# One group of picks less in tile 6 and none in tile 7 of an embedding and interaction kernel, with GpSimd gathering those fields

## The chip, the cores and the metric

The kernel runs on one core of a Trainium2 chip. The metric is the device time of one execution in microseconds (us). The median of three executions of the kernel before is 433.8 us, the lowest 433.0 and the highest 434.97.

## The reference

1024 samples, 39 embedding fields, 16 numbers per embedding. Each field has its own table, of 1000 to 125000 rows. The rows that the ids name are looked up, pass through two compressed interaction layers (CIN), and then through a small dense network:

```python
e = jnp.stack([tbl_0[ids[:, 0]], ..., tbl_38[ids[:, 38]]], axis=1)   # [1024, 39, 16]
...
for W in weights:                                                    # W0: 1521 x 128, W1: 4992 x 128
    mi = Xi.shape[1]
    z = jnp.einsum('bmd,bnd->bdmn', X0, Xi)
    z = z.reshape(z.shape[0], z.shape[1], M0 * mi)
    Xi = jnp.einsum('bdp,po->bod', z, W)
    res.append(Xi)
...
h = jnp.concatenate([z, dense_ctx], axis=1)
h = jnp.maximum(h @ W_top1 + b_top1, 0.0)
h = jnp.maximum(h @ W_top2 + b_top2, 0.0)
y = h @ W_top3
```

All is computed in float32.

## The kernel before

The batch is cut into 8 tiles of 128 samples (`t` from 0 to 7), and each tile into 4 chunks (`q` from 0 to 3); `(t, q)` names a chunk and `c = 4t + q` counts them. A chunk has 6 steps `s`. Every engine has its own instruction list, which it works off in order, and semaphores join the lists. The fields are sorted so that 18 fields with small tables (1000 or 1250 rows) come first.

**How a tile's rows come into SBUF.** `rows_sb` holds two tiles (even, odd), samples on the partitions. A field's rows arrive in one of two ways, and `LOOKED_UP[t]` (line 63) says how many of the first fields of tile `t` take the first:

- Picks, in groups of three fields. SP loads the ids spread over the partitions (`next_hot_ids`, 323), ScalarE takes their distance (`far`, 588), VectorE compares it (`small_hot`, 408), TensorE multiplies the result, which is one-hot, with a table that is kept in SBUF (`pick_next` and `pick_blocks`, L903; three products into one PSUM bank), and VectorE chooses one row of ten out of each block (`small_select`, 417, four instructions, the last a reduce, L441).
- Gathers. GpSimd issues one indirect DMA (L392) for each further field, from field `looked_up(t)` to 38. It goes tile by tile. Ahead of each tile it waits until the tile two before has been turned, since the rows of the two share a place.

**What happens with them.** In `repeat(t + 1)` (465), at step (3, 0) of tile `t`, VectorE waits for all picks and all gathers of tile `t + 1` and copies the rows twice more beside themselves (L471, L473). TensorE turns them so that fields lie on the partitions (`turn_s` and `turn_rows`, L745), at steps (2, 3) and (2, 4) of tile `t`; ScalarE copies the result to `s_sb` (L629); SP loads shifted copies of it into `a_sb` and `b_sb` (L287, L292). VectorE multiplies these (`product`, L506, six for each chunk), and TensorE multiplies the products with the weights (`weigh`, L778), which is most of its work. It has in between: left-over products (L796), `turn_x` (L807), the pair sums of the second layer (L820), its weights (`sum_x2`, L837), and the dense layers of the tile before (L851, L852, L861, L870).

**What sets the order around the change.** VectorE works about one chunk ahead of TensorE: a product of chunk `c` waits only for TensorE's step in chunk `c - 2`. So VectorE's repeat in chunk (t, 3) comes before TensorE's turn in chunk (t, 2). The picks of tile `t + 1` are issued at steps (1, 2) and (1, 3) of tile `t` (`PICK_AT`, two groups for tiles 3 to 7, three for tile 2), and their selects on VectorE stand behind step (2, 5) (`SELECT_AT`). In the loop over the chunks the lists of TensorE and VectorE have, cut to these lines:

```python
# TensorE, chunk(t, q), in step s
if (q, s) in PICK_AT and selected_by_chunks(t + 1, PICK_AT.index((q, s))):
    pick_next(t + 1, PICK_AT.index((q, s)))
if (q, s) in TURN_AT[t > 0]:
    turn_s(t + 1, TURN_AT[t > 0].index((q, s)))
# VectorE, chunk(t, q), in step s
if (q, s) == REPEAT_AT:
    repeat(t + 1)
```

The waits with which tile `t`'s rows are met: `repeat` waits on `gathered[u]` for `all_gathered(t)`, and `turn_s` waits on `rows_repeated` for `2 * (t + 1) + 1`.

Of the kernel before, what the change touches and what calls it, by code (L numbers as in the profile page):

```python
# [35 lines left out]
TILES = BATCH // TILE  # L36
# [23 lines left out]
Z_SLOTS = 2 * STEPS  # L60


LOOKED_UP = [18, 18, 9, 6, 6, 6, 6, 6]
PICKED_FIRST, PICKED_NEXT = 2, 2
HOT = max(LOOKED_UP[2:])

# [11 lines left out]
HOT_AT = (0, 3)  # L78
# [21 lines left out]
def build(nc, ctx_t, ids, small_ids, hot_ids, tables, w0_mn, w0_nm, w1, wt1, wt1_rest, wt2, bt2, wt3,  # L100
# [6 lines left out]
    banks = small // PER_BANK  # L107
    assert small == banks * PER_BANK == LOOKED_UP[0] == LOOKED_UP[1]
    lines = [table.shape[0] // BLOCK for table in tables[:small]]

    with ExitStack() as ctx:
# [64 lines left out]
        def small_table(f):  # L176

            return hot_tables[0:lines[f], f, :] if f < HOT else rest_tables[0:lines[f], f - HOT, :]
# [68 lines left out]
        def wait(engine, semaphore, value):  # L247

            if value > 0:
                engine.wait_ge(semaphore, value)  # L250

        def looked_up(t):

            return LOOKED_UP[t]

# [4 lines left out]
        def selected_by_chunks(t, k):  # L260

            return picked_first(t) + k < looked_up(t) // PER_BANK
# [22 lines left out]
        def load_turned(queue, t, q, n, j):  # L285

            queue.dma_start(a_sb[j * FIELDS:(j + 1) * FIELDS, q % 2, n, :],  # L287
                            rows_of_x(t, q, TURNS[j] + FORWARD[n], FIELDS)).then_inc(a_in[q % 2][n], 16)
# [9 lines left out]
        @block.sync  # L298
        def _(sp):
            by_sample = ids.rearrange("(t p) f -> p t f", p=TILE)  # L300

            def first_small_ids(t):

                sp.dma_start(small_ids_sb[:, :], small_ids[t:t + 1, :].to_broadcast([128, small * TILE])
                             ).then_inc(small_ids_in, 16)

            sp.dma_start(ids_sb[:, 0, :], by_sample[:, 0, :]).then_inc(first_ids_in, 16)
            first_small_ids(0)
            sp.dma_start(consts_sb[:, :], consts).then_inc(consts_in, 16)
            for f in range(small):  # L310
                sp.dma_start(small_table(f)[:, 0:BLOCK * DIM], tables[f].rearrange("(p h) d -> p (h d)", h=BLOCK)
                             ).then_inc(small_in[f // PER_BANK], 16)
            sp.dma_start(wt1_ctx[:, :], wt1_rest).then_inc(ctx_in, 16)
            sp.dma_start(ctx_sb[:, :], ctx_t).then_inc(ctx_in, 16)
            sp.wait_ge(far_ready, 1)
            first_small_ids(1)
            sp.dma_start(ids_sb[:, 1:, :], by_sample[:, 1:, :]).then_inc(ids_in, 16)
            sp.dma_start(ident_sb[:, :], ident).then_inc(ident_in, 16)
            for weights, dst in ((w0_mn, w0_sb), (w0_nm, w0_other)):
                sp.dma_start(dst[:, :, :], weights.rearrange("(t p) o -> p t o", p=128)).then_inc(w0_in, 16)  # L320
            sp.dma_start(bt2_sb[:, :], bt2).then_inc(bias_in, 16)

            def next_hot_ids(t):

                size = looked_up(t) * TILE
                wait(sp, far_ready, t)
                sp.dma_start(hot_ids_sb[:, 0:size], hot_ids[t - 2:t - 1, 0:size].to_broadcast([128, size])
                             ).then_inc(hot_ids_in, 16)

            def chunk(t, q):  # L330

                c = CHUNKS * t + q
                if c > 1 and q != 1:
                    load_extra(c - 1)
                if q == 0:
                    sp.wait_ge(s_ready, 4 * (t + 1))
                wait(sp, z_ready, 1 if c == 1 else STEPS * (c - 1))
                for j in range(len(TURNS)):
                    if c or j == 2:
                        load_turned(sp, t, q, 0, j)  # L340
                for shift in SHIFTS[1:]:
                    if c or shift != FIRST_BY_ACT:
                        load_shifted(sp, t, q, shift)
                if c and q == 0:
                    load_extra(c)
                for j in range(len(TURNS)):
                    if c >= CHUNKS or c == j == 0:
                        load_turned(sp, t, q, 1, j)

            def load_extra(c):  # L350

                sp.wait_ge(near_ready, c + 1)
                wait(sp, w0_done, STEPS * (c - 1))
                slots = slice(c % 2 * STEPS, (c % 2 + 1) * STEPS)
                sp.dma_start(z_sb[STACK:, slots, :],
                             near_sb[LEFT:, :]).then_inc(extra_in[c % 2], 16)

            def sum_weights(k):

                m = slice(W1_PARTS[k], W1_PARTS[k + 1])  # L360
                sp.dma_start(w1_sb[:, m, :], w1.rearrange("(m n) o -> n m o", n=OUT)[:, m, :]).then_inc(w1_in[k], 16)

            def top_weights():

                sp.dma_start(wt1_sb[:, :, :], wt1.rearrange("(c p) h -> p c h", p=128)).then_inc(top_in, 16)
                sp.dma_start(wt2_sb[:, :, :], wt2.rearrange("(c p) h -> p c h", p=128)).then_inc(top_in, 16)
                sp.dma_start(wt3_sb[:, :], wt3).then_inc(top_in, 16)

            sum_weights(0)
            for t, q in every_chunk:  # L370
                chunk(t, q)
                if (t, q) in W1_AT:
                    sum_weights(1 + W1_AT.index((t, q)))
                if (t, q) == (0, 3):
                    top_weights()
                if (t, q) == (0, 3) or t and q == 2 and t + 2 < TILES:
                    next_hot_ids(t + 2)
            load_extra(CHUNKS * TILES - 1)
            sp.wait_ge(last_y_ready, 1)
            sp.dma_start(out, y_sb[:, :, :].rearrange("p j b -> p (j b)")).then_inc(stored, 16)  # L380
            sp.wait_ge(stored, 16)
# [15 lines left out]
        def _(dve):  # L397
# [128 lines left out]
            def chunk(t, q):  # L526

                c = CHUNKS * t + q
                if c >= 3:
                    keep_x1g(c - 2)  # L530
                near_products(t, q)
                for s in range(STEPS):
                    product(t, q, s)
                    if s == DIAGONAL_AT and q % 2:
                        diagonals(c - 1)
                    if (q, s) == ADD_AT and t >= 2:
                        add_context(t - 2)
                    if t + 1 < TILES:
                        if (q, s) == HOT_AT and t:
                            small_hot(t + 1)  # L540
                        if t == 0 and (q, s) in NEXT_SELECT_AT:
                            k = PICKED_FIRST + NEXT_SELECT_AT.index((q, s))
                            small_select(1, k, next_banks[k])
                        for k in range(PARTS):
                            if (q, s) == SELECT_AT[k] and selected_by_chunks(t + 1, k):
                                small_select(t + 1, picked_first(t + 1) + k, wide[k])
                        if (q, s) == REPEAT_AT:
                            repeat(t + 1)
# [38 lines left out]
        def _(act):  # L587
# [93 lines left out]
            def chunk(t, q):  # L681
                c = CHUNKS * t + q
                if c + 1 < CHUNKS:
                    wait(act, z_ready, STEPS * c if c else 3)
                    for j in range(len(TURNS)):
                        load_turned(act, 0, c + 1, 1, j)
                if c == 0:
                    squares(0, 1)
                    return
                if c == 1:  # L690
                    first_x1g()
                keep_sums(c, 0, 2)
                if q == 0 and t >= 2:
                    keep_h1(t - 2)
                keep_sums(c, 2, PARTS)
                if q == 0 and t >= 2:
                    keep_h2(t - 2)
                if q == 1 and t >= 2:
                    keep_y(t - 2)
                if q == 2 and t + 1 < TILES:  # L700
                    for n in range(4):
                        keep_s(t + 1, n)
                if q == 3 and t + 2 < TILES:
                    far(t + 2)
                if c + 1 < CHUNKS * TILES:
                    squares(*divmod(c + 1, CHUNKS))
                if t >= 1 and q == (2 if t == TILES - 1 else 3):
                    keep_z2(t - 1)
# [358 lines left out]
```

## Time and profile before

| | us |
|---|---|
| median of 3 executions | 433.8 |
| the profiled execution | 430.35 |
| its span, first to last instruction | 428.5 |

The granted clock of TensorE is 0.972 of full over the span. One execution was profiled; times in its trace count from the start of the span. PE is TensorE's matmul, PEld its weight load, DVE VectorE, ACT ScalarE, POOL GpSimd, SP SyncE. A float32 product of the program stands in the trace as two MATMUL records. In a row of a timeline the square brackets behind the work hold the engine's idle time ahead of it and what ended it.

### The profile page before, as it was taken

Reading aid. Unit: us, or ns where it says so; the run is one execution under the profiler, and the core shown is the slowest. Engines: PE = TensorE matmul, PEld = TensorE weight load, DVE = VectorE, ACT = ScalarE, POOL = GpSimd, SP = SyncE. Lnnn points to the kernel's source line nnn. Section 1 sums busy time; section 2 is a strip of 40 time slices with the busy share of each in tenths; the row PEclk is TensorE's granted clock in tenths of the full one; section 3 lists DMA queues with packets and bytes.
Section 4 is the critical chain, followed back from the end, with each engine's and each line's share of the span. In section 5 each row is a group of like instructions: output and inputs, shape, how many; then the busy total and the mean of one; then the engine's idle time right before and its main releaser. Section 6 shows DMA issues by size and latency. Waiting matters only on the chain.

```text
span 428.5 us, 10424 instructions
## 1 busy us (share of the span) xinstructions
PE 386.4 (90%) x4150; PEld 370.4 (86%) x4150; DVE 244.4 (57%) x415; ACT 174.7 (41%) x471; POOL 260.5 (61%) x241
## 2 busy tenths in 40 slices
PE   0816959888999999999999999999999999989987
PEld 0706959787899999999999999999999999979986
DVE  0767778366936863668447763778266935724111
ACT  3051114555243535444543535363436354533311
POOL 5778778877788887877877877777777200000000
PEclk9968589999999999999999999999999999999999
DMA  5873698656526641556155724563355315430000
GB/s 167 237 181 108 169 231 242 204 153 179 135 73 177 181 132 31 180 159 182 21 151 169 191 55 131 155 192 86 88 169 159 111 34 181 156 121 15 2 0 2
DMA packets 45695, 56.90 MB, mean 133 GB/s; under 512 B 9796, under 2 KB 23471, under 8 KB 45390
## 3 DMA queue, kind: packets, MB, share of 16 engines
q1 hardware_dynamic: 37255, 52.99, 41.1%
q0 software_dynamic: 7584, 1.96, 4.4%
q10 hardware_dynamic: 806, 1.28, 1.2%
q8 instruction: 33, 0.54, 0.5%
q14 instruction: 17, 0.13, 0.1%
HBM read 13.66 MB, written 0.00 MB: 32 GB/s over the span
## 4 chain that ended last, share of the span: by engine, by line
PE 74%; SPq 6%; POOL 5%; DMA 4%; issue 4%; ACT 3%; DVE 3%; ACTq 0%; DVEq 0%
PE acc L778 33%; PE top_ps L837 14%; PE wide L820 6%; POOL rows_sb L392 5%; PE wide L745 4%; SPq L287 4%; PE top_ps L861 3%; PE wide L796 3%; PE wide L903 2%; SPq L292 2%; PE xg_ps L837 2%; PE xg_ps L807 2%; PE top_ps L851 2%; DMA a_sb<-s_sb 2%; ACT squares_sb L678 2%
## 5 line engine op out<-in xcount | busy, mean ns | idle before, releaser
L392 POOL DMA_INDIRECT rows_sb<-in_tbl,ids_sb x237 | 260.3, 1098 | 74.2 <-issue 71.9
L778 PE MATMUL acc<-w_sb,z_sb 128*128 128x128 f32 (+1 forms) x1536 | 202.7, 281 | 8.7 <-DVE z_sb L506 6.6
L778 PEld LDWEIGHTS acc<-w_sb,z_sb 128*128 128x128 f32 (+1 forms) x1536 | 187.8, 196 | 11.9 <-DVE z_sb L506 7.5
L642 ACT COPY g_sb<-wide 128x320 f32<-128x320 f32 x124 | 90.0, 733 | 159.1 <-PE wide L820 159.1
L506 DVE TENSOR_TENSOR z_sb<-b_sb,a_sb 117x512 f32<-117x512 f32 x192 | 125.4, 686 | 46.9 <-DMA b_sb<-s_sb 32.5
L837 PE MATMUL top_ps<-g_sb,w_sb 128*128 128x128 f32 x546 | 72.7, 278 | 1.6 <-ACT y_sb L668 1.6
L837 PEld LDWEIGHTS top_ps<-g_sb,w_sb 128*128 128x128 f32 x546 | 66.0, 192 | 2.9 <-ACT y_sb L668 1.8
L492 DVE TENSOR_TENSOR x1g_sb<-acc,left_sb 128x512 f32<-128x512 f32 x31 | 21.3, 688 | 55.6 <-PE acc L778 55.2
L678 ACT ACTIVATE squares_sb<-s_sb 32x128 f32<-32x128 f32 x124 | 37.9, 306 | 15.6 <-issue 13.3
L634 ACT COPY left_sb<-wide 128x128 f32<-128x128 f32 x124 | 40.8, 329 | 0.0
L820 PE MATMUL wide<-xd_sb,x1g_sb 32*128 32x80 f32 x1024 | 33.4, 267 | 1.4 <-DVE x1g_sb L492 1.4
L820 PEld LDWEIGHTS wide<-xd_sb,x1g_sb 32*128 32x128 f32 x1024 | 31.8, 188 | 1.9 <-DVE x1g_sb L492 1.7
L484 DVE TENSOR_TENSOR near_sb<-s_sb,a_sb 78x512 f32<-78x512 f32 x32 | 21.8, 682 | 19.5 <-DMA a_sb<-s_sb 19.5
L745 PE MATMUL wide<-ident_sb,rows_sb 128*120 128x128 f32 x128 | 18.2, 291 | 7.5 <-DVE rows_sb L459 7.5
L441 DVE TENSOR_REDUCE rows_sb<-block_sb 128x48 f32<-128x480 f32 x25 | 24.2, 968 | 0.9
L745 PEld LDWEIGHTS wide<-ident_sb,rows_sb 128*120 128x120 f32 x128 | 16.6, 186 | 8.3 <-issue 8.3
L629 ACT COPY s_sb<-wide 120x512 f32<-120x512 f32 x30 | 16.3, 593 | 15.6 <-PE wide L745 15.6
L515 DVE TENSOR_TENSOR xd_sb<-xg_ps,consts_sb 128x624 f32<-128x624 f32 x16 | 12.9, 805 | 14.2 <-PE wide L820 14.1
L903 PE MATMUL wide<-hot_tables,early_hot 125*128 125x161 f32 (+1 forms) x18 | 5.2, 484 | 12.6 <-DVE early_hot L415 12.6
L796 PE MATMUL wide<-w_sb,squares_sb 32*128 32x128 f32 x248 | 15.9, 327 | 0.7
L903 PEld LDWEIGHTS wide<-hot_tables,early_hot 125*128 125x128 f32 (+1 forms) x18 | 4.8, 333 | 12.6 <-DVE early_hot L415 12.6
L861 PE MATMUL top_ps<-h_sb,wt_sb 128*128 128x128 f32 x112 | 14.8, 275 | 0.0
(89 smaller groups left out, 251.6 us busy)
## 6 DMA issues: line engine op xcount, KB each, us to landing
b_sb<-s_sb SPq DMA_DIRECT2D x95, 234.0 KB
a_sb<-s_sb SPq DMA_DIRECT2D x179, 78.0 KB
z_sb<-near_sb SPq DMA_DIRECT2D x31, 132.0 KB
rows_sb<-in_tbl,ids_sb POOLq DMA_INDIRECT x237
small_ids_sb<-in_small_ids SPq DMA_DIRECT2D x2, 1152.0 KB, 7.3
hot_ids_sb<-in_hot_ids SPq DMA_DIRECT2D x5, 384.0 KB
w_sb<-in_w SPq DMA_DIRECT2D x2, 640.0 KB
wt_sb<-in_wt SPq DMA_DIRECT2D x2, 512.0 KB
```

The lines of the kernel that those rows point to most:

```text
L392: nc.gpsimd.indirect_dma_start(rows_sb[:, u, f * DIM:(f + 1) * DIM], None, tables[f], bass.IndirectOffsetOnAxis(ap=ids_sb[:, t, f:f + 1], ...
L441: nc.vector.tensor_reduce(rows_sb[:, t % 2, fields.start * DIM:fields.stop * DIM].rearrange("p (f d) -> p f d", d=DIM), block_sb[:, :, :, ...
L506: nc.vector.tensor_tensor(z_sb[0:STACK, c % 2 * STEPS + s, :], b_sb[:, q % 2, shift - 1, :], a_sb[:, q % 2, n, :], ALU.mult).then_inc(z_re ...
L634: nc.scalar.copy(left_sb[:, r * OUT:(r + 1) * OUT], wide[r][:, SUMS:SUMS + OUT]).then_inc(left_ready, 1)
L642: nc.scalar.copy(kept_samples(c - 1)[:, r], summed(r)).then_inc(g_ready, 1)
L678: nc.scalar.activation(squares_sb[g * PART:(g + 1) * PART, c % 2, :], x, ACT.Square).then_inc(squares_ready, 1)
L745: last = nc.tensor.transpose(wide[n][0:HEIGHT, k * TILE:(k + 1) * TILE], rows[:, DS * n + k, :], ident_sb[:, :])
L778: last = nc.tensor.matmul(acc[c % 2][:, g * OUT:(g + 1) * OUT], z_sb[rows, slot, g * 128:(g + 1) * 128], w0_sb[rows, s, :], start=(c > 0 a ...
L796: last = nc.tensor.matmul(wide[g][:, SUMS:SUMS + OUT], squares_sb[part, c % 2, :], w0_sb[part, STEPS, :], start=True, stop=True)
L820: last = nc.tensor.matmul(wide[r][:, g * PAIR * EXT:(g + 1) * PAIR * EXT], x1g_sb[part, c % 2, g, :], xd_sb[part, c % 2, g, :, :].rearrang ...
L837: last = nc.tensor.matmul(bank[:, 0:TILE], w1_sb[:, m, :], g_sb[:, t % 2, m, :], start=(m == 0), stop=(m == FIELDS - 1))
L861: last = nc.tensor.matmul(top_ps[:, k * TILE:(k + 1) * TILE], wt2_sb[:, n, k * 128:(k + 1) * 128], h1_sb[:, n, :], start=(n == 0), stop=(n ...
```

## The change

Tile 6 takes its first three fields by picks and not six, and tile 7 takes none by picks. GpSimd gathers these fields: 36 gathers for tile 6 and 39 for tile 7 in place of 33 each. Since tile 7 has no picks, the load of its ids, their distance and the comparison are left out too. The largest count of tiles 2 to 7, which sizes the tables kept in SBUF (`HOT`), stays 9.

```diff
-LOOKED_UP = [18, 18, 9, 6, 6, 6, 6, 6]
+LOOKED_UP = [18, 18, 9, 6, 6, 6, 3, 0]
...
-                if (t, q) == (0, 3) or t and q == 2 and t + 2 < TILES:
+                if (t, q) == (0, 3) or t and q == 2 and t + 2 < TILES and looked_up(t + 2):
                     next_hot_ids(t + 2)
...
-                        if (q, s) == HOT_AT and t:
+                        if (q, s) == HOT_AT and t and looked_up(t + 1):
                             small_hot(t + 1)
...
-                if q == 3 and t + 2 < TILES:
+                if q == 3 and t + 2 < TILES and looked_up(t + 2):
                     far(t + 2)
```

## Rows read from the trace of the kernel before

**Rows 1.** Busy time of engines: us, share of the span, instructions.

```profile
PE 386.4 (90%) x4150; PEld 370.4 (86%) x4150; DVE 244.4 (57%) x415; ACT 174.7 (41%) x471; POOL 260.5 (61%) x241
```

**Rows 2.** The chain that ended last by engine, and a group: busy us, mean ns.

```profile
PE 74%; SPq 6%; POOL 5%; DMA 4%; issue 4%; ACT 3%; DVE 3%; ACTq 0%; DVEq 0%
...
L441 DVE TENSOR_REDUCE rows_sb<-block_sb 128x48 f32<-128x480 f32 x25 | 24.2, 968 | 0.9
```

**Rows 3.** Gathers in two windows: window, length, busy (count), clock, DMA share, GB/s.

```profile
245.50:291.10 45.60, 35.46 (x33) 1.00 0.49 141
291.10:335.20 44.10, 33.97 (x33) 1.00 0.45 126
```

**Rows 4.** Timeline of GpSimd: start, us, engine, line, operation, idle ahead of it.

```profile
28.61 1.30 POOL L392 DMA_INDIRECT rows_sb<-in_tbl,ids_sb  x1 [0.30 <-issue]
...
117.84 2.81 POOL L392 DMA_INDIRECT rows_sb<-in_tbl,ids_sb  x1 [0.30 <-issue]
...
290.01 0.94 POOL L392 DMA_INDIRECT rows_sb<-in_tbl,ids_sb  x1 [0.30 <-issue]
291.26 0.95 POOL L392 DMA_INDIRECT rows_sb<-in_tbl,ids_sb  x1 [0.30 <-issue]
...
333.84 1.14 POOL L392 DMA_INDIRECT rows_sb<-in_tbl,ids_sb  x1 [0.30 <-issue]
```

**Rows 5.** Timeline of VectorE, same columns.

```profile
31.18 0.24 DVE L459 COPY rows_sb<-rows_sb 128x160 f32<-128x160 f32 x1 [1.99 <-DMA rows_sb<-in_tbl,ids_sb]
...
117.36 2.48 DVE L506 TENSOR_TENSOR z_sb<-b_sb,a_sb 117x512 f32<-117x512 f32 x4
...
295.23 0.81 DVE L471 COPY rows_sb<-rows_sb 128x1248 f32<-128x1248 f32 x1 [1.26 <-DMA rows_sb<-in_tbl,ids_sb]
...
340.46 0.80 DVE L471 COPY rows_sb<-rows_sb 128x1248 f32<-128x1248 f32 x1
341.18 0.18 DVE L473 COPY rows_sb<-rows_sb 128x48 f32<-128x48 f32 x1
```

**Rows 6.** Timeline of TensorE's matmuls around the turns of tiles 6 and 7.

```profile
300.43 1.04 PE L745 MATMUL wide<-ident_sb,rows_sb 128*120 128x128 f32 x8
...
332.04 0.99 PE L903 MATMUL wide<-hot_tables,hot_sb 125*128 125x161 f32 x6
332.87 1.05 PE L778 MATMUL acc<-w_sb,z_sb 128*128 128x128 f32 x8
...
345.81 1.04 PE L745 MATMUL wide<-ident_sb,rows_sb 128*120 128x128 f32 x8
346.69 1.06 PE L778 MATMUL acc<-w_sb,z_sb 128*128 128x128 f32 x8
...
362.22 1.06 PE L778 MATMUL acc<-w_sb,z_sb 128*128 128x128 f32 x8
```

**Rows 7.** TensorE early: timeline, then windows (length, busy, granted clock, DMA share, GB/s).

```profile
31.52 3.65 PE L745 MATMUL wide<-ident_sb,rows_sb 128*120 128x128 f32 x16 [7.54 <-DVE rows_sb L459]
...
42.14 2.05 PE L763 MATMUL acc<-w_sb,near_sb 78*128 78x128 f32 x8 [3.60 <-DVE near_sb L484]
...
58.55 3.26 PE L778 MATMUL acc<-w_sb,z_sb 128*128 128x128 f32 x16 [4.41 <-DVE z_sb L506]
...
31.50:35.00 3.50, 3.48 (x17) 0.50 0.05 5
...
42.10:52.50 10.40, 10.36 (x51) 0.51 0.65 165
...
58.50:62.50 4.00, 3.95 (x32) 0.57 1.05 234
```

**Rows 8.** Windows of all engines: PE, PEld, DVE, ACT, POOL, clock, DMA share, GB/s.

```profile
296.00:302.00 6.00, 6.00 (x79) 5.92 (x73) 3.98 (x8) 3.97 (x10) 4.50 (x5) 1.00 0.05 6
346.00:350.00 4.00, 4.00 (x38) 4.00 (x37) 0.00 (x0) 2.81 (x7) 0.00 (x0) 1.00 0.02 4
```

## The prediction

> Tiles and chunks are counted from 0 as in the code: the seventh tile is tile 6, the last is tile 7, and (6,2) is chunk 2 of tile 6. Times with two decimals are places in the trace of before, in us.
>
> **What bounds the kernel now.** I read the busy table first, then the chain of work, then the timelines of TensorE, GpSimd and VectorE around the two turns that the change can touch. TensorE is busy 90% of the span; GpSimd, whose only work is gathers, 61% [rows 1]. The chain of work lies on TensorE for 74% [rows 2], and GpSimd's 5% are the gathers of tile 0. So on average GpSimd looks free. The averages mislead here: all its work lies before 334.98, one gather after another with a gap of 0.30 and nothing else, also where its waits for freed rows stand (at tile 7's first gather too), so it never waits [rows 4]. It is a second, unbroken line of work with deadlines. Tile t's deadline is the repeat in front of TensorE's turn of t (L745), and what counts is the distance there.
>
> From the counts: the 237 gathers are 21, 21, 30 and five times 33, so tile 6's last one is the 204th (290.01 to 290.95) and tile 7's are the 33 from 291.26 to 334.98 [rows 3, 4]. Tile 6: the repeat ran at 295.23 after 1.26 of waiting for a gather's DMA, and the turn began at 300.43 [rows 5, 6]. Tile 7: gathers issued by 334.98, repeat at 340.46 without a wait, turn at 345.81 [rows 4 to 6]. Tile 7 has 345.81 − 334.98 = 10.8 from the last issue to the turn, and of that the landing and the repeat need their part. TensorE comes to both turns without an idle, so TensorE, not the gathers, sets them now.
>
> **What is removed.** Tile 6 loses one group of picks, tile 7 both: 3 groups of 3 products (6 instructions in the trace each). On TensorE a group takes the step from its start to the next: 332.87 − 332.04 = 0.83 [rows 6]; 3 × 0.83 = 2.49. The first 0.83 lies before tile 6's turn, the other 1.66 before tile 7's. All lie on TensorE's unbroken stretch, so 2.49 is what the change could win. On VectorE three selects fall away, each of four instructions, the longest a reduce of 0.97 [rows 2] and some 2 in all, and ScalarE, VectorE and SP lose tile 7's distance, comparison and id load (tile 6's shrink to half). These lie beside TensorE's work: nothing, as long as TensorE is covered by products made ahead, which the missing idles there show. Tile 7's picks, selects and id preparation gone also take away that VectorE could be late for the repeat; it will be early instead, and wait in it.
>
> **What is added.** 3 gathers for tile 6 and 6 for tile 7, on an engine with no gap, so tile 6's last ends 3 gathers later and tile 7's 9 later.
> Tile 6: the 207th gather is the one that now ends three after 290.95: 290.95 + 3 × 1.25 + 0.1 = 294.8. In the 2 to 6 us that follow, the DMA engines are at 5% [rows 8], so it should land as the first tile's last gather did: issued 28.61 its repeat at 31.18, 1.3 behind the gather's own end of 29.91 [rows 4, 5]. That gives 296.1, and two copies to 297.1, against a turn at 300.43 − 0.83 = 299.60. With the slow landing that tile 6 had (295.23 − 290.95 = 4.3 [rows 4, 5]) it would be 299.1 + 1.0 = 300.1, half a us late. I take no wait here.
> Tile 7: a gather costs at least 0.945 + 0.30 = 1.245; the 33 of tile 7 took 33.97 + gaps, 1.33 each [rows 3]. Nine more from 334.98: 11.2 at the floor, 12.0 at the mean, end at 346.2 to 347.0. Which? Gathers are long where VectorE works beside them, and in most of this stretch VectorE stands in the repeat and waits for just these; so near the floor, 346.5. Landing: DMA engines at 2% behind 346 [rows 8], so 1.3 (bound 4.3) gives 347.8. The repeat: 0.80 + 0.18, as a pair 0.98 from 340.46 [rows 5], and 0.1 to reach TensorE (31.42 to 31.52 for the same step in tile 0 [rows 5, 7]): 348.9. TensorE, freed of 2.49, is there at 345.81 − 2.49 = 343.32. It waits 5.6.
>
> The wait stands in front of everything TensorE has queued: the rest of (6,2), (6,3), all of tile 7. The repeat holds VectorE too: behind it are the products 1 to 5 of (6,3), about 0.62 each by the four of 2.48 [rows 5], and the diagonals. TensorE needs the first only some 6 us after the turn and (7,0) 16.4 after it (362.22 − 345.81 [rows 6]), so they hide; and ScalarE's copies of the turned rows and SP's loads of tile 7 follow the turn at the distances they have now. So from the turn on the program runs as before, later by 348.9 − 345.81 = 3.1. The 2.49 is in that already: it was given away waiting.
>
> **The clock.** After three idles of TensorE, 7.5, 3.6 and 4.4 long, the granted clock was at or near its lower level of 1.2 GHz: 0.50 from 31.5 to 35, 0.51 from 42.1 to 52.5, 0.57 from 58.5 to 62.5 [rows 7]. 5.6 lies among these three. Cost at the lower level: 16 records of L745 took 3.65 from 31.52 on, and at full clock 8 take 346.69 − 345.81 = 0.88 to the next work and 1.04 to their own end, so 16 take 1.92; 1.7 lost [rows 6, 7]. The 62.5 stretch gives as much (4.0 × 0.43), the long one 10.4 × 0.49 = 5.1. I take 1.7, bounds 0 and 5.1. This step has no row in the stage itself.
>
> **Sum.** 3.1 + 1.7 = 4.8. The profiled execution took 430.35 (span 428.5 and 1.85 around it): 435.15. The median of before, 433.8, is 3.45 above the profiled one; the stall is a difference between two engines' positions and I carry it over unchanged: 438.6.
>
> **A rule beside it.** Gathers of up to 2.8 stand beside runs of VectorE work, as the one from 117.84 during four products [rows 4, 5]. The Trainium skill (SBUF — State Buffer, the part with "The single rule") says that VectorE and GpSimd share one port pair under an exclusive lock: an instruction of VectorE with two SBUF inputs contends with GpSimd's reads, a reduce does not contend at all. By that rule the nine late gathers, beside a waiting VectorE, go at the floor, 11.2 against 12.0 at the mean; the sum would be 4.5 by the one and 5.3 by the other.
>
> **The rivals.**
> A, the win comes through: GpSimd is fast enough, no wait at either turn, −2.5, 431.3. The deciding point: the last gather must end by 343.32 − 0.1 − 0.98 − 1.3 = 340.9, 5.3 before the floor's 346.2. The time above the floor in the 66 gathers of tiles 6 and 7 is 35.46 + 33.97 − 66 × 0.945 = 7.1 [rows 3]; three quarters of it would have to go with VectorE's three lost selects. For it: something does stretch those gathers. Against it: the products, which stay, are far more VectorE work than 3 × 2.0.
> B, it evens out: half of that excess in tile 7's stretch (33.97 − 31.2 = 2.8) vanishes and the clock holds; at the floor the turn is at 346.2 + 1.3 + 0.98 + 0.1 = 348.6, less 1.4 is 347.2, +1.4 and within 0.5%, 435.2.
> C, slower still: a landing of 4.3 instead of 1.3 (+3.0), and/or the long stay at the lower clock (+3.4): turn 6.1 late, +7.8 to +11.2, 441.6 to 445.0. For it: the only landing in this half that was waited for, tile 6's, was the slow one, and one lower clock of three stayed long. Against it: SP was loading shifted rows around 290, and no such loads are under way behind 346.
> That the change doesn't do what it says isn't a case: the counts follow from the list, and the tables kept in SBUF keep their size.
>
> **How the numbers follow.** Forecast (+2.3 to +7.5) 0.72, A 0.06, B 0.10, C 0.12. 0.5% (2.2 us) is about what a measurement of this kernel can tell from no change. So faster 0.06, same 0.10, slower 0.84. The range: from +2.1 (floor, quick landing, clock held: 348.6 − 345.81 = 2.8, less 0.7 for faster gathers) to +9.7, which takes in a slow landing or a long lower clock but not both at full: 435.9 to 443.5.
>
> **What would show it.** 246 gathers, the last starting near 345 to 346; the turn's repeat (L471) of tile 7 waiting some 10 us for a gather's DMA; TensorE idle near 5.6 before L745 of tile 7, put down to rows_sb; the granted clock at 1.2 GHz for some 3.5 us from there; no idle before tile 6's turn; 18 fewer L903 records. Wrong would be: no idle at tile 7's turn (A), gathers well under 1.33 apart in the whole of tiles 6 and 7 (B), or a landing over 2 us behind the last gather's end (C).

## The result and the profile after

| | before | after |
|---|---|---|
| median of 20 executions, us | 431.84 | 436.39 |
| lowest to highest | 429.72 to 436.61 | 432.67 to 442.23 |
| profiled execution (its span) | 430.35 (428.5) | 442.23 (440.4) |

The ratio is 1.0085, 95% interval 1.0059 to 1.0111, which of 431.84 is +3.7 us (2.5 to 4.8): the change makes the kernel slower. A ratio, here and below, leaves out every execution that is more than 1.5% above the fastest of its own kernel: so it gives less here than the two medians over all 20, which lie 4.55 apart, and more in e9 to e12, where one execution of before is as short as 426.74 and 12 of its 23 fall out. The executions shown ahead of the prediction were three; over 20 the median of before came out 2.0 lower than over these three. The profiled execution of after is the longest of its 20, so its end is not read against before's directly; its stages are.

The busy table of after, which answers to [rows 1], and the granted clock in 40 slices:

```profile
PE 391.9 (89%) x4132; PEld 374.7 (85%) x4132; DVE 238.5 (54%) x402; ACT 173.7 (39%) x470; POOL 272.0 (62%) x250
...
PEclk9958769989999999999999999999999779989989
```

TensorE has 18 records less, GpSimd nine gathers more, and there are dips of the clock at 80% of the span and behind, where before had none.

GpSimd's timeline (start, us), to be held against [rows 4]: the last of tile 6's 36 gathers is the one at 293.70, and the last of tile 7's 39 the one at 348.38.

```profile
293.70 1.71 POOL L392 DMA_INDIRECT rows_sb<-in_tbl,ids_sb  x1 [0.30 <-issue]
...
348.38 0.95 POOL L392 DMA_INDIRECT rows_sb<-in_tbl,ids_sb  x1 [0.30 <-issue]
```

VectorE's repeats of tiles 6 and 7 and what followed, against [rows 5]:

```profile
297.92 0.81 DVE L471 COPY rows_sb<-rows_sb 128x1248 f32<-128x1248 f32 x1 [3.33 <-DMA rows_sb<-in_tbl,ids_sb]
...
337.81 0.68 DVE L506 TENSOR_TENSOR z_sb<-b_sb,a_sb 117x512 f32<-117x512 f32 x1
350.71 0.81 DVE L471 COPY rows_sb<-rows_sb 128x1248 f32<-128x1248 f32 x1 [12.21 <-DMA rows_sb<-in_tbl,ids_sb]
```

TensorE around the two turns, against [rows 6]:

```profile
301.05 1.04 PE L745 MATMUL wide<-ident_sb,rows_sb 128*120 128x128 f32 x8
...
344.06 1.06 PE L778 MATMUL acc<-w_sb,z_sb 128*128 128x128 f32 x8
351.67 1.97 PE L745 MATMUL wide<-ident_sb,rows_sb 128*120 128x128 f32 x8 [6.55 <-DVE rows_sb L473]
353.43 1.92 PE L778 MATMUL acc<-w_sb,z_sb 128*128 128x128 f32 x8
...
385.13 1.16 PE L778 MATMUL acc<-w_sb,z_sb 128*128 128x128 f32 x8
387.93 1.86 PE L837 MATMUL top_ps<-g_sb,w_sb 128*128 128x128 f32 x8 [1.64 <-ACT y_sb L668]
```

and its windows there (window, length, busy, granted clock, DMA share, GB/s):

```profile
348.00:351.60 3.60, 0.00 (x0) 0.50 0.05 5
351.70:357.00 5.30, 5.30 (x25) 0.50 0.00 0
...
384.00:388.00 4.00, 2.36 (x37) 1.00 0.48 144
388.00:392.00 4.00, 4.00 (x21) 0.57 0.52 173
```

What is to be seen: tile 6's repeat now waits 3.33 for a gather, but the turn at 301.05 comes without an idle. At tile 7 VectorE stands 12.21 in the repeat, TensorE stands 6.55 in front of the turn, and it comes out of this idle at half clock, 1.2 GHz, until 357: turned groups that took 1.04 before take 1.97.

**An account that all profiles keep.** The turn is the start of L745 for tile 7. In the profile of before the turn of tile 7 starts at 345.81 and the span ends 82.7 later. Let L be what TensorE loses behind the turn to a lower clock, summed over windows of 1 us as busy time × (1 − granted clock). Then for every kernel here whose turn has its old place, span = turn + 82.7 + L. Beside it stand the end of the last gather and TensorE's idle at the turn (e1 to e12 are the experiments below; e7 and e12 have the turn elsewhere):

| profile | last gather ends | turn of tile 7 | idle ahead | L | turn + 82.7 + L | span |
|---|---|---|---|---|---|---|
| before | 334.98 | 345.81 | none | 0 | 428.5 | 428.5 |
| after | 349.33 | 351.67 | 6.55 | 6.2 | 440.6 | 440.4 |
| e1, after again | 347.75 | 350.13 | 5.30 | 3.8 | 436.6 | 436.5 |
| e9, after again | 348.71 | 351.05 | 4.05 | 2.5 | 436.3 | 436.2 |
| e2, picks gone | 336.06 | 348.10 | none | 1.7 | 432.5 | 432.4 |
| e3, gathers alone | 344.95 | 347.35 | 2.83 | 1.7 | 431.7 | 431.8 |
| e10, gathers alone | 344.98 | 347.34 | 1.56 | 0 | 430.0 | 430.1 |
| e4, idle filled | 350.14 | 352.48 | 2.61 | 3.4 | 438.6 | 438.5 |
| e5, after delayed | 346.53 | 349.68 | none | 1.7 | 434.1 | 434.0 |
| e6, before delayed | 330.98 | 355.70 | none | 0 | 438.4 | 438.4 |
| e8, three and three | 342.00 | 344.36 | 1.57 | 0 | 427.1 | 427.2 |
| e11, three and three | 344.59 | 346.86 | 2.70 | 1.6 | 431.2 | 431.3 |

Where TensorE idled, the turn starts 2.27 to 2.40 behind the end of the last gather. Where it did not, the turn starts when TensorE gets there. So the time is the later of two lines, GpSimd's and TensorE's, plus a fixed rest and the clock. Behind the turn the program ran as before: 82.7 fits all of them within 0.2. L is not all lost at the turn: of the 6.2 of after 2.9 are, of the 3.8 of e1 2.1, and the 1.7 of e2 and of e5 were lost some 67 us behind it, in kernels that don't idle at the turn.

### The profile page after: what moved, and what is told of

Read it like the earlier page. It is cut to its first block, busy times and chain, and to the rows that moved or that the text cites. A ratio compares the mean times of both kernels' runs of the same rounds, so it can differ in the third digit from the quotient of the medians.

```text
span 440.4 us, 10366 instructions
## 1 busy us (share of the span) xinstructions
PE 391.9 (89%) x4132; PEld 374.7 (85%) x4132; DVE 238.5 (54%) x402; ACT 173.7 (39%) x470; POOL 272.0 (62%) x250
## 4 chain that ended last, share of the span: by engine, by line
POOL 61%; PE 18%; issue 17%; ACT 1%; DMA 1%; POOLq 0%; DVE 0%; DVEq 0%; ACTq 0%
POOL rows_sb L392 61%; PE acc L778 6%; PE top_ps L837 4%; PE xg_ps L837 2%; PE wide L820 1%; PE wide L745 1%; PE top_ps L861 1%; DMA rows_sb<-in_tbl,ids_sb 1%; PE wide L796 1%; PE top_ps L851 0%; PE wide L990 0%; ACT g_sb L642 0%; PE top_ps L852 0%; DMA ids_sb<-in_ids 0%; PE xg_ps L807 0%
## 5 line engine op out<-in xcount | busy, mean ns | idle before, releaser
L392 POOL DMA_INDIRECT rows_sb<-in_tbl,ids_sb x246 | 271.8, 1105 | 77.0 <-issue 74.7
L837 PE MATMUL top_ps<-g_sb,w_sb 128*128 128x128 f32 x546 | 74.0, 281 | 1.6 <-ACT y_sb L668 1.6
L837 PEld LDWEIGHTS top_ps<-g_sb,w_sb 128*128 128x128 f32 x546 | 67.2, 195 | 3.0 <-ACT y_sb L668 1.8
L820 PE MATMUL wide<-xd_sb,x1g_sb 32*128 32x80 f32 x1024 | 34.3, 272 | 0.8 <-DVE x1g_sb L492 0.8
L820 PEld LDWEIGHTS wide<-xd_sb,x1g_sb 32*128 32x128 f32 x1024 | 32.7, 193 | 1.3 <-DVE x1g_sb L492 1.1
L745 PE MATMUL wide<-ident_sb,rows_sb 128*120 128x128 f32 x128 | 20.0, 310 | 14.1 <-DVE rows_sb L459 7.6
L745 PEld LDWEIGHTS wide<-ident_sb,rows_sb 128*120 128x120 f32 x128 | 17.9, 190 | 15.6 <-issue 8.9
L441 DVE TENSOR_REDUCE rows_sb<-block_sb 128x48 f32<-128x480 f32 x22 | 21.3, 967 | 0.8
```

Source lines behind the costliest of these rows:

```text
L392: nc.gpsimd.indirect_dma_start(rows_sb[:, u, f * DIM:(f + 1) * DIM], None, tables[f], bass.IndirectOffsetOnAxis(ap=ids_sb[:, t, f:f + 1], ...
L441: nc.vector.tensor_reduce(rows_sb[:, t % 2, fields.start * DIM:fields.stop * DIM].rearrange("p (f d) -> p f d", d=DIM), block_sb[:, :, :, ...
L745: last = nc.tensor.transpose(wide[n][0:HEIGHT, k * TILE:(k + 1) * TILE], rows[:, DS * n + k, :], ident_sb[:, :])
L820: last = nc.tensor.matmul(wide[r][:, g * PAIR * EXT:(g + 1) * PAIR * EXT], x1g_sb[part, c % 2, g, :], xd_sb[part, c % 2, g, :, :].rearrang ...
L837: last = nc.tensor.matmul(bank[:, 0:TILE], w1_sb[:, m, :], g_sb[:, t % 2, m, :], start=(m == 0), stop=(m == FIELDS - 1))
```

## The experiments

Each series ran beside the kernel before on one chip: e1 to e4, e5 to e8, e9 to e12. Its medians there were 432.97 (35 executions), 432.97 (33) and 433.45 (23). Single executions of one kernel mostly spread by 1.6 to 3.6 us (standard deviation), so a median of 12 has an error of about 1 us, and differences between two kernels under 2 us mean little by themselves. The positions in the traces decide more than the times.

**e1: the changed kernel again.** No edit.

> The changed kernel once more, beside the others on one chip, for a second profile of it. Theory (the turn of tile 7 waits for the nine later gathers, and TensorE's clock falls in that idle): the turn is again some 3 to 6 us later than in the kernel before, the idle of TensorE ahead of it 5 to 7 us, and the time 1.005 to 1.012 of before. Rival (the rise comes from the early part of the kernel, and the idle at the turn is made good later): the time from the turn to the end is shorter than the 82.7 us that the kernel before has there.

436.71, +3.7 by the medians, which is 1.0086 and in the range; the ratio is 1.0042 (0.9982 to 1.0102), which is below it. TensorE:

```profile
350.13 1.97 PE L745 MATMUL wide<-ident_sb,rows_sb 128*120 128x128 f32 x8 [5.30 <-DVE rows_sb L473]
```

The turn is 4.3 later than in before's trace (350.13 − 345.81) and the idle 5.30, as the theory has it. The rival is out: from the turn to the end it takes 436.5 − 350.13 = 86.4, more than 82.7 and not less. It is made good nowhere.

**e2: the picks gone, their gathers not issued.** Fields 3 to 5 of tile 6 and 0 to 5 of tile 7 are not looked up at all.

```diff
+GATHERED_FROM = [18, 18, 9, 6, 6, 6, 6, 6]
...
-            return 16 * sum(FIELDS - (looked_up(k) if k else EARLY_FIELDS) for k in range(t % 2, t + 1, 2))
+            return 16 * sum(FIELDS - (GATHERED_FROM[k] if k else EARLY_FIELDS) for k in range(t % 2, t + 1, 2))
...
-                for f in range(looked_up(t), FIELDS):
+                for f in range(GATHERED_FROM[t], FIELDS):
```

> The picks are left out as in the change, but the gathers that replace them are not issued (fields 3 to 5 of tile 6 and 0 to 5 of tile 7 aren't looked up at all). Theory: TensorE comes 2.5 us earlier to the turn of tile 7 and finds the rows there, no idle, so 0.994 of before (-2.5 us). Rival (picks are hidden in other waits of TensorE, and the change wins nothing with them): 1.000.

430.07, −2.9; ratio 0.9942 (0.9899 to 0.9985). The picks are worth about what their rows say, 0.58% (0.15 to 1.01) against 2.5 of 431.8, also 0.58%. VectorE's repeat waits for nothing, and the turn follows without idle:

```profile
341.56 0.80 DVE L472 COPY rows_sb<-rows_sb 128x1248 f32<-128x1248 f32 x1
...
348.10 1.04 PE L746 MATMUL wide<-ident_sb,rows_sb 128*120 128x128 f32 x8
```

So the change throws away a real win. The win is in the times alone: the execution that was profiled is a long one (434.25), and its turn is 2.3 later than before's, not 2.5 earlier.

**e3 and e10: the gathers alone.** The kernel before, with nine gathers more into a place of their own.

```diff
+SPARE_FROM = [18, 18, 9, 6, 6, 6, 3, 0]
...
+        spare_sb = sbuf("spare_sb", [TILE, 2, 6 * DIM])
...
-                for f in range(looked_up(t), FIELDS):
+                for f in range(SPARE_FROM[t], FIELDS):
...
+                    into = spare_sb if f < looked_up(t) else rows_sb
```

> The nine gathers are added but the picks stay (the gathers' rows go to a place that nothing reads). Theory: gathers alone set the turn of tile 7, and the picks lie in front of the wait, so the time is that of the changed kernel within 1 us, about 1.0085 of before, with an idle at the turn that is some 1.7 us shorter than in the changed kernel. Rival (the parts add up: the gathers cost 6.2 us, the picks give 2.5 back): 1.014.

e3: 434.37, +1.4; ratio 1.0029 (0.9976 to 1.0081); that is 2.3 under the changed kernel where "within 1 us" was expected, a miss in the time. TensorE's idle was 2.83 against 5.30 in e1. The last gather ended 2.80 earlier, and TensorE came 0.31 earlier (344.52 against 344.83), though it had three groups of picks more to do:

```profile
343.46 1.06 PE L781 MATMUL acc<-w_sb,z_sb 128*128 128x128 f32 x8
347.35 1.50 PE L748 MATMUL wide<-ident_sb,rows_sb 128*120 128x128 f32 x8 [2.83 <-DVE rows_sb L476]
```

> The nine gathers added and the picks kept, again, since it came out 2.3 us under the changed kernel where the theory said the same within 1 us. Theory (picks before the wait are free, the first result was the spread of 12 executions): within 1.2 us of the changed kernel of this series. Rival (gathers whose place isn't that of the picked rows, or whose picks stay, make GpSimd's line end earlier): again 2 us or more under it, with the last gather near 345.

> The changed kernel beside the next three on one chip. Theory: 435.5 to 437 us, 3 to 4.5 over the kernel before, with a wait of TensorE at tile 7's turn whose length follows from the end of the last gather (345 to 350 in the traces so far) and TensorE's own arrival.

In this series the changed kernel (e9, 6 executions) gave 438.00, +4.6 and above the 435.5 to 437 that was expected, with a ratio of 1.0187 (1.0122 to 1.0253); the gathers alone (e10, 8 executions) gave 437.96 with 1.0199 (1.0131 to 1.0267). By the medians over all executions these are 1.0105 and 1.0104. The turns:

```profile
351.05 1.97 PE L745 MATMUL wide<-ident_sb,rows_sb 128*120 128x128 f32 x8 [4.05 <-DVE rows_sb L473]
...
347.34 1.13 PE L748 MATMUL wide<-ident_sb,rows_sb 128*120 128x128 f32 x8 [1.56 <-DVE rows_sb L476]
```

The first is e9's, the second e10's. If the parts added up, the kernel that keeps the picks would be 2.5 slower than the changed one. It was 2.3 faster in e3 and level in e10, differences with an error between 1 and 2 us each, so the added-parts rival fails: all the picks are done, and nothing is paid for them once the gathers are late. The rival of "2 us or more under it" is not borne out in e10's time. In the traces the last gather of both e3 and e10 did end near 345, and that of e1 and e9 at 347.75 and 348.71. Most of that difference is not the picks' doing: it stands at the last gather of tile 4 already, which ended at 193.42 and 194.05 against 196.57 and 196.38, in a part where both kernels do the same. The profiles of before and of e6, whose lists are the same up to there, had 198.48 and 191.61. So it is the spread of executions, as far as these traces can tell; that `spare_sb` and the place that it takes have a part in it is not ruled out.

**e4: the idle filled.** Six products that nobody reads, in front of the wait.

```diff
+BUSY = 6
...
+                if t == TILES - 1 and half == 0:
+                    pe.wait_ge(g_ready, PARTS * (CHUNKS * (t - 1) + 1) + 1)
+                    pe.wait_ge(left_ready, PARTS * (CHUNKS * (t - 1) + 1) + 1)
+                    for k in range(BUSY):
+                        nc.tensor.matmul(wide[0][:, :], ident_sb[:, :], w0_sb[:, 0:4, :].rearrange("p s o -> p (s o)"),
+                                         start=True, stop=True)
```

> The changed kernel with six products of 128x512 on TensorE in front of the wait for tile 7's rows; nothing reads what they give. They take about 0.9 us each at full clock, so they fill most of the idle. Theory (the idle costs its length and then 1.7 to 2.6 us at the lower clock): the turn comes where it comes in the changed kernel, the granted clock stays at 1.00 behind it, and the time is 1.7 to 2.6 us under the changed kernel's. Rival (the clock behind the idle costs nothing that counts): the same time as the changed kernel.

436.13, +3.2; ratio 1.0098 (1.0054 to 1.0141). 0.6 under e1, within the spread: neither the theory nor the rival is shown by the time. The trace tells why it couldn't be clean, the gathers ended late (350.14) and left an idle of 2.61:

```profile
344.55 5.32 PE L756 MATMUL wide<-w_sb,ident_sb 128*128 128x512 f32 x12
352.48 1.96 PE L746 MATMUL wide<-ident_sb,rows_sb 128*120 128x128 f32 x8 [2.61 <-DVE rows_sb L474]
...
352.50:356.00 3.50, 3.50 (x17) 0.52 0.02 5
356.00:362.00 6.00, 6.00 (x73) 1.00 0.21 62
```

The clock fell all the same. The loss at the turn is 1.7 (3.50 × 0.48), against 2.9, 2.1 and 2.5 in the three profiles of the changed kernel. What the clock costs there is read from these rows; that filling the idle wins it back was not shown.

**e5 and e6: TensorE delayed ahead of the turn.** The same four products in the changed kernel (e5) and in the kernel before (e6):

```diff
+                        if (t, q, s) == (TILES - 2, 1, 3):
+                            pe.wait_ge(g_ready, PARTS * CHUNKS * t + PARTS)
+                            pe.wait_ge(left_ready, PARTS * CHUNKS * t + PARTS)
+                            for k in range(4):
+                                nc.tensor.matmul(wide[3][:, :], ident_sb[:, :],
+                                                 w0_sb[:, 0:4, :].rearrange("p s o -> p (s o)"), start=True, stop=True)
```

> The changed kernel with four products of 128x512 on TensorE at step (1, 3) of tile 6, some 15 us ahead of the turn of tile 7; nothing reads what they give. They keep TensorE 3.6 us. Theory (the gathers' line sets the turn, so what TensorE loses ahead of it disappears in the wait): the idle at the turn is 3.6 us shorter than without them, 2 to 3 us, and the time is that of the changed kernel or up to 1 us above. Rival (the rise is added work that TensorE bears): 3.6 us over the changed kernel.

> The kernel before with the same four products at the same place. Theory: TensorE's line sets the time here, no wait at the turn, so the whole 3.6 us come on top, 1.0083 of before, and the changed kernel with the same delay is at most 1 us slower than this one. Rival: TensorE has slack ahead of the turn, under 2 us on top.

e6: 437.35, +4.4; ratio 1.0089 (1.0055 to 1.0123). e5: 435.66, +2.7; ratio 1.0067 (1.0034 to 1.0100), below the +3.7 to +4.6 of the changed kernel without the delay. The changed kernel without the delay did not run in this series; against +3.7 and +4.6 in the others, 3.6 more would have been +7.3 to +8.2. So the same work costs the kernel before about 4 us and the changed kernel nothing that can be told. With it the changed kernel is 1.7 faster than the kernel before by the medians, which with an error of near 1 us is a sign and no proof. TensorE in e5:

```profile
334.95 3.67 PE L945 MATMUL wide<-w_sb,ident_sb 128*128 128x512 f32 x8 [0.77 <-ACT left_sb L634]
...
348.79 1.06 PE L778 MATMUL acc<-w_sb,z_sb 128*128 128x128 f32 x8
349.68 1.04 PE L745 MATMUL wide<-ident_sb,rows_sb 128*120 128x128 f32 x8
```

Gathers that end at 346.53, VectorE's wait in the repeat down to 4.61, no idle of TensorE where 2 to 3 us were expected, and 1.04 for the turned group: full clock. The products with the wait of 0.77 ahead of them took 4.44. Without them TensorE would have come at 345.24 and, by the 2.34 of the other traces, have waited until 348.87: 3.6 of the 4.4 lie in that wait and 0.8 come on top. The gathers of this execution ended early, which is why no idle was left. And in e6:

```profile
355.70 1.04 PE L745 MATMUL wide<-ident_sb,rows_sb 128*120 128x128 f32 x8
```

No idle either, with the gathers at their end since 330.98. This turn is 9.9 later than in before's trace; the products are 3.6 of it, and the rest that execution had lost earlier. These two runs tell the theory from "added work costs time".

**e7: the turn two steps later.** In the changed kernel:

```diff
-TURN_AT = [[(2, 3), (2, 4)], [(2, 3), (2, 4)]]
+TURN_AT = [[(2, 3), (2, 4)], [(2, 3), (2, 4)], [(2, 5), (3, 0)]]
...
-                        if (q, s) in TURN_AT[t > 0]:
-                            turn_s(t + 1, TURN_AT[t > 0].index((q, s)))
+                        at = TURN_AT[2 if t == TILES - 2 else t > 0]
+                        if (q, s) in at:
+                            turn_s(t + 1, at.index((q, s)))
```

and in ScalarE's list the squares of (6, 3) ahead of its copies.

> The changed kernel with tile 7's turn two steps later in TensorE's list (at (2, 5) and (3, 0) of tile 6), and ScalarE's squares of (6, 3) ahead of its copies of the turned rows. Theory (position of the turn against the last gather): some 3.5 us of TensorE's work now lie in front of the wait, so the idle is 2 to 3 us, and the time is 3 to 4 us under the changed kernel's, 0.999 to 1.002 of before. Rival (tile 7's first products become late since its turned rows are late): the idle moves behind the turn, to the first step of tile 7, and the time stays that of the changed kernel.

434.18, +1.2; ratio 1.0033 (1.0001 to 1.0066), just above the range. Two and a half of the three to four us came, held against the +3.7 of e1 in another series:

```profile
345.10 1.06 PE L780 MATMUL acc<-w_sb,z_sb 128*128 128x128 f32 x8
348.79 1.13 PE L747 MATMUL wide<-ident_sb,rows_sb 128*120 128x128 f32 x8 [2.63 <-DVE rows_sb L473]
...
372.52 1.16 PE L863 MATMUL top_ps<-h_sb,wt_sb 128*128 128x128 f32 x8 [1.82 <-ACT h_sb L658]
...
346.20:348.70 2.50, 0.00 (x0) 1.00 0.03 3
348.80:353.00 4.20, 4.20 (x38) 1.00 0.01 4
```

The idle is 2.63, the clock stays at 1.00. The rival has a share: a new wait of 1.82, not in front of tile 7's first step but at the dense layer in (7, 0), for ScalarE.

**e8 and e11: three fields by picks in both tiles.**

```diff
-LOOKED_UP = [18, 18, 9, 6, 6, 6, 3, 0]
+LOOKED_UP = [18, 18, 9, 6, 6, 6, 3, 3]
```

> Three fields by picks in tile 6 and three in tile 7: two groups of picks fewer than before and six gathers more. Theory: the last gather ends 3.75 us earlier than in the changed kernel, TensorE comes 0.83 us later, so the idle at the turn is 0 to 2 us, under what the three idles were that a lower clock followed, and the time is 0.996 to 1.001 of before. Rival (any gather added at the end costs in full): half way between before and after, 1.004.

> Three and three fields by picks, again, for its time against the kernel before. Theory: TensorE's two groups of picks (1.66 us) against a wait of 0 to 2 us at the turn: 0.996 to 1.001 of before.

e8: 431.56, −1.4; ratio 0.9994 (0.9957 to 1.0031). e11: 433.49, 0.0; ratio 1.0049 (0.9994 to 1.0105). Idles of 1.57 and 2.70, where 0 to 2 were expected. The first ratio lies in the range, the second above it. The rival's 1.004 lies outside e8's interval and inside e11's. It is about the balance point: nothing that can be told from the kernel before.

**e12: three and three, with the later turn** (e7's edit and e8's).

> Three and three fields by picks with tile 7's turn two steps later (at (2, 5) and (3, 0)). Theory: with six gathers more the last ends near 342 and TensorE comes some 3.5 us later to the turn, so no wait there, and the two groups of picks are won in full, less the 1.8 us that the later turn took in the first step of (7, 0) before: 0.996 to 1.000. Rival (the later turn costs more than it spares): above the kernel with the turn in its old place by 1 us or more.

432.43, −1.0 by the medians; ratio 1.0061 (1.0015 to 1.0106) by the executions that are left in. The trace has the turn at 346.98 without an idle, as forecast, then idles of 0.93 and 0.43 in (7, 0). (The text above puts e7's 1.82 at that tile's first step; it is at its dense layer.) The ratio is above the range of 0.996 to 1.000, the medians (0.9976) lie in it; the rival, 1 us or more above e11, is not seen, as e12's median is 1.06 below it. No version is shown to be faster than before.

## Why the prediction was right, and where it was not

The mechanism held: the changed kernel waits at tile 7's turn for its later gathers, and the picks' win is spent in that wait. What failed is the last step of the sum, the carry-over of 3.45 us from the profiled execution to the median, and smaller terms were off too, partly against each other.

- **What sets tile 7's turn: right.** e2 and e3 with e10 do the two halves alone, e5 and e6 show that work on TensorE ahead of the turn is free in one kernel and not in the other.
- **The picks' 2.49: right** as a price (e2), and right that it is given away waiting (e5 against e6, and e3 and e10, which do the picks and are not slower than the changed kernel).
- **Tile 6: right**, no idle at its turn. Its last gather ended at 295.41, 295.12 and 294.28 in the three profiles of the changed kernel, for 294.8. The landing took 297.92 − 295.41 = 2.5, between the bounds. The turn came at 301.05 and not at 299.60.
- **The last gather: mis-sized.** "Near the floor, 346.5" was 349.33, 347.75 and 348.71 in the three profiles of the changed kernel. The last eight gathers, from 339.62 on, do run at the floor of 1.25. The miss lies ahead of them: the other 31 of tile 7 took (339.62 − 295.41) / 31 = 1.43 each, where the sum used before's 1.33 for 33 of them; in e1 it was 1.38 (32 of them, up to 339.32), in e9 1.43 (33, up to 341.51). Before's 33 took 44.0 in its own profile and 46.4 and 47.8 in e2 and e6, which issue the same ones: the one profile had a quick stretch.
- **Landing and repeat: right.** 1.38 + 0.96 = 2.34 from the end of the last gather to the turn, against 2.4.
- **TensorE's arrival: too early.** 343.32 was forecast; 345.1, 344.8 and 347.0 came. With all picks kept it was 345.81 in before, 344.5 in e3 and 345.8 in e10, so the spread of executions hides the 2.49 in the traces. The wait, forecast 5.6, was 6.55, 5.30 and 4.05; that 5.30 lies so near is luck in part: in e1 the gathers were 1.3 late and TensorE 1.5.
- **The clock: right that it falls, low by 0.4 to 1.2.** 2.9, 2.1 and 2.5 lost at the turn, 1.7 forecast. Two more falls behind the turn in after (3.3 in all) and one in e1 (1.7) had no term; e2, e4, e5 and e11 have one each as well, before has none. What brings them in one execution and not in another stays open.
- **The step that failed is the carry-over:** "the stall is a difference between two engines' positions and I carry it over unchanged: 438.6". It says that an execution of before that is longer by some amount stays longer by it with the change. A kernel that waits for gathers ends at last gather + 2.4 + 82.7 + clock, and does not care how late TensorE got there; e5 shows 3.6 us of lateness disappear, and e6 shows them stay where nothing waits. So what an execution of before lost on TensorE ahead of the turn, beyond the profiled one, mustn't be added again. Without the carry-over the sum stood at 435.15, and with it at 438.6; 436.39 was measured, and 1.0085 of before's 431.84 is 435.5. The other half of the miss is the base: the median of three, 433.8, was 2.0 above that of twenty. On 431.84 the same 4.8 would have given 436.6, so the two medians alone don't convict the carry-over; e5 and e6 do. The rise was forecast as 4.8 (1.1%); the ratio says 3.7, the medians 4.55. That it comes so near is luck in part: gathers (1.3 to 2.8 late) and clock pushed it up, and that most executions of before are themselves later than the profiled one (431.84 against 430.35) took it back.
- **The rivals.** A (the win comes through) needed a last gather at 340.9; none of the seven profiles with 246 gathers and the old turn came under 344.95. B (it evens out) looks like e10: last gather 344.98, idle 1.56, clock held, span 430.1, +1.6. But e10 keeps the picks. No profile of the changed kernel is like it; its shortest execution, 432.67, has a span of 430.9, which by the account leaves 348.2 for turn and L, so a last gather by 345.8 at the latest (an estimate). B is the good end of the spread and not shown to be more. C (slow landing) was not seen at tile 7, where 1.38 passed between the last gather and the repeat; its long stay at the lower clock neither.

## What to carry to other kernels

An engine that is 61% busy can be the next bound, if its work is one unbroken line with deadlines: compare the end of each batch with the moment at which the bounding engine needs it, and spend only that distance (here 10.8 less 2.4, some 8 us, less the spread of both lines; nine gathers cost 11 to 12). Once the line is late, whatever was saved on the waiting engine ahead of the wait is worth nothing, and the wait may also cost clock. And a wait between two engines may not be added to another execution's time: the later line alone gives the end.

## What the runs showed of the hardware that was not expected

In these traces a gather is stretched for as long as VectorE works without a pause on products whose two inputs lie in SBUF. In the profile of the changed kernel, in tile 4:

```profile
191.38 0.94 POOL L392 DMA_INDIRECT rows_sb<-in_tbl,ids_sb  x1 [0.30 <-issue]
192.62 4.87 POOL L392 DMA_INDIRECT rows_sb<-in_tbl,ids_sb  x1 [0.31 <-issue]
...
191.77 0.69 DVE L492 TENSOR_TENSOR x1g_sb<-acc,left_sb 128x512 f32<-128x512 f32 x1 [1.57 <-PE acc L778]
...
192.98 3.69 DVE L506 TENSOR_TENSOR z_sb<-b_sb,a_sb 117x512 f32<-117x512 f32 x6
```

The six products end at 196.67, the gather 0.82 behind. All eight gathers over 2.4 us in the profile of before ended 0.81 to 0.82 behind a product too. The gather of 0.94 ahead of it ran beside a sum of VectorE that takes one of its inputs (`acc`) from PSUM, and was not stretched. Over all gathers of a profile the time above 0.945 each was 31.8 to 39.9 us, and it moves the end of GpSimd's line: in the seven profiles with 246 gathers and the old turn, the end less this time is 309.8 to 310.3. That is more than the 2.8 that the prediction allowed for. The Trainium skill (SBUF — State Buffer, "The single rule") has VectorE instructions with two SBUF inputs contend with a GpSimd instruction that reads SBUF; the rows agree, and so do the gathers of 0.94 while VectorE stood in the repeat.

After an idle of much the same length the granted clock fell or held: it fell after 2.83 (e3) and 2.61 (e4), and held at 1.00 after 2.70 (e11) and 2.63 (e7). After the wait of 1.64 at 387.93 of the changed kernel it fell (0.57 from 388 to 392), after that of 1.65 in e9 TensorE went on at full speed:

```profile
386.95 1.16 PE L837 MATMUL top_ps<-g_sb,w_sb 128*128 128x128 f32 x8 [1.65 <-ACT y_sb L668]
```

1.16 for what took 1.86 in the changed kernel's first profile. The fall behind 387.93 cost 4.00 × 0.43 = 1.7 us. Over the profiles of the table L is 0 to 6.2, so part of the spread of single executions is this.
